# Cross-attention and binarized FFN: one run per partition for context and projection weights, and 128-row operands for the 16-row products

**Profile.** The page is one execution under the profiler, slowest core; times in us unless marked ns, Lnnn a source line. Parts: engine busy times, 40 slices in busy tenths (PEclk is TensorE's granted clock), DMA queues, the critical chain, the costliest instruction groups (busy, mean ns, idle before and its releaser), DMA issues.

```text
span 317.9 us, 6186 instructions
## 1 busy us (share of the span) xinstructions
PE 295.7 (93%) x2055; PEld 202.9 (64%) x2055; DVE 254.2 (80%) x578; ACT 273.2 (86%) x463; POOL 226.7 (71%) x364
## 2 busy tenths in 40 slices
PE   5789968759999999999999999999999999999994
PEld 4544745527676767676767676766676666667773
DVE  1479899969889989898989898968995867847353
ACT  2348976969999999999999999999999999898760
POOL 2068774978869999999999999975675648492431
PEclk9996558599999999999999999999999999999998
DMA  7595764984544757474757574717360806324211
GB/s 223 195 373 149 130 121 111 181 168 89 122 89 81 203 98 187 109 187 114 170 114 182 104 180 41 183 36 168 50 149 0 151 14 137 59 76 99 102 66 66
DMA packets 85183, 40.33 MB, mean 127 GB/s; under 512 B 77464, under 2 KB 80672, under 8 KB 85152
## 3 DMA queue, kind: packets, MB, share of 16 engines
q1 hardware_dynamic: 84240, 39.90, 54.0%
q10 hardware_dynamic: 912, 0.05, 0.2%
HBM read 12.80 MB, written 8.39 MB: 67 GB/s over the span
## 4 chain that ended last, share of the span: by engine, by line
PE 77%; DVE 8%; DMA 6%; POOL 3%; SPq 2%; ACT 2%; issue 2%; ACTq 0%; POOLq 0%; DVEq 0%
PE psZ L1466 34%; PE psY L1451 34%; PE psW L1427 4%; PE psW L1407 3%; DMA ctx_sb<-in_ctx 3%; DMA xT_lo<-w_sb 1%; DMA sgn1T<-h_hi 1%; POOL xh L494 1%; DVE st_raw L812 1%; DVE ctxT L852 1%; SPq L362 1%; POOL rstd L486 1%; PE psZ L1255 1%; PE psW L1255 1%; DVE x L935 1%
## 5 line engine op out<-in xcount | busy, mean ns | idle before, releaser
L945 DVE SCALAR_TENSOR_TENSOR h_lo<-psY,h_scale,h_hi 128x1024 f16<-128x1024 f32 x64 | 81.6, 1276 | 42.6 <-ACT h_hi L662 42.4
L1466 PE MATMUL psZ<-sgn2T,h_hi 128*128 128x256 f16 x512 | 113.5, 273 | 0.0
L1466 PE MATMUL psZ<-sgn2T,h_lo 128*128 128x256 f16 x512 | 113.5, 273 | 0.0
L1451 PE MATMUL psY<-xT_hi,sgn1T 128*128 128x512 f16 x256 | 97.1, 379 | 4.2 <-DVE h_lo L945 2.3
L1451 PE MATMUL psY<-xT_lo,sgn1T 128*128 128x512 f16 x256 | 97.0, 379 | 0.0
L653 ACT ACTIVATE psY<-psY,b_col,alpha1x 128x512 f32<-128x512 f32 x128 | 91.2, 747 | 6.7 <-PE psY L1451 5.4
L534 POOL TENSOR_TENSOR w_sb<-w_sb,x1b 128x256 f32<-128x256 f32 x62 | 45.3, 761 | 46.4 <-DVE w_sb L959 46.4
L662 ACT ACTIVATE h_hi<-psY,h_scale 128x1024 f16<-128x1024 f32 x64 | 71.1, 1111 | 4.3 <-PE psZ L1466 0.4
L1466 PEld LDWEIGHTS psZ<-sgn2T,h_hi 128*128 128x128 f16 x512 | 50.1, 98 | 9.6 <-issue 0.8
L1466 PEld LDWEIGHTS psZ<-sgn2T,h_lo 128*128 128x128 f16 x512 | 50.1, 98 | 8.9
L523 POOL TENSOR_TENSOR x1b<-x,b_bc 128x256 f32<-128x256 f32 x64 | 44.8, 732 | 2.0
(11 more groups left out here) (165 smaller groups left out, 425.2 us busy)
## 6 DMA issues: line engine op xcount, KB each, us to landing
out_x<-w_sb SPq DMA_DIRECT2D x15, 512.0 KB, 3.2
x_in<-in_x SPq DMA_DIRECT2D x4, 512.0 KB, 6.7
ctx_sb<-in_x SPq DMA_DIRECT2D x4, 512.0 KB, 3.9
w_sb<-in_L_ffn_w SPq DMA_DIRECT2D x2, 1024.0 KB, 7.6
wkq<-in_x SPq DMA_DIRECT2D x4, 512.0 KB, 4.5
ctx_sb<-in_ctx SPq DMA_DIRECT2D x1, 1024.0 KB, 9.0
wvv<-in_x SPq DMA_DIRECT2D x2, 512.0 KB, 3.8
vh_tile<-in_x SPq DMA_DIRECT2D x2, 512.0 KB, 4.4
```

What stands on the lines that cost most here:

```text
L945: nc.vector.scalar_tensor_tensor(out=h_lo[q][:, :, :], in0=psY[q % 2][:, :, :], scalar=h_scale[:, :], in1=h_hi[q][:, :, :], op0=ALU.mult, ...
L1451: last = nc.tensor.matmul(psY[q % 2][:, c % 2, :], sgn1T[:, c, k, :], part[b % 2][:, :, k, :], start=(n == 0), stop=(n == 2 * KD - 1))
L1466: last = nc.tensor.matmul(Z[n][:, (j % 2) * D:(j % 2 + 1) * D].rearrange("p (k t) -> p k t", k=KD), part[q][:, u, j * P:(j + 1) * P], sgn2 ...
```

**Old kernel.**

| what | before |
|---|---|
| median of three runs | 320.63 us |
| profiled execution, its time / its span | 320.09 us / 317.9 us |
| busy: TensorE / ScalarE / VectorE / GpSimd | 295.7 / 273.2 / 254.2 / 226.7 us |
| mean granted TensorE clock | 0.948 of full speed |
| load of Wk and of Wq, issue to landing (256 KB each) | 3.1 and 3.4 us |
| load of the context in the chain that ended last (1024 KB) | 8.95 us |
| first product of the loop begins | 64.94 us |

**Task.**

```python
# x: (16, 512, 256); ctx: (16, 64, 256); one attention head of width 16, all f32
q = layernorm(x) @ Wq;  k = ctx @ Wk;  v = ctx @ Wv
qh = q @ wq_h + bq_h;  kh = k @ wk_h + bk_h;  vh = v @ wv_h + bv_h
scores = where(mask, -1e9, qh @ kh.T / sqrt(16))
x = x + tile(softmax(scores) @ vh, 16) @ Wo
h = gelu(layernorm(x) @ binarized(w1).T + b1)      # 256 -> 1024
x = x + h @ binarized(w2).T + b2                   # 1024 -> 256
```

**Patch.** Wk, Wq, Wv, the three heads and the context are loaded with consecutive rows of DRAM on one partition, `(p k)` in place of `(k p)`. The order of the contracted rows changes with that, so the turns read their 128 columns with a stride of two elements, and the copies of the context and of the query side out of PSUM put the results back in order with strides. Besides, the operands of the 16-row products (`bq_rep`, `wqhT`, `wo_sum`, `khT`, `vh_tile`) get 128 rows, filled with zeros by GpSimd at the start, and the products contract over all 128.

```diff
-        bq_rep = sb("bq_rep", [HD, P])
+        bq_rep = sb("bq_rep", [P, P])
-        wqhT = sb("wqhT", [HD, D])
+        wqhT = sb("wqhT", [P, D])
-        wo_sum = sb("wo_sum", [V_AT + HD, D])
-        khT = sb("khT", [HD, B * SK])
+        wo_sum = sb("wo_sum", [P, D])
+        khT = sb("khT", [P, B * SK])
...
+        def tokens(tile, k, h):
+
+            return tile[:, k, :].rearrange("p (q n) -> p q n", n=KT)[:, :, h * (KT // NH):(h + 1) * (KT // NH)]
...
+            def paired_rows(w):
+                return w.rearrange("(p k) n -> p k n", p=P)
...
+            def load_paired(dst, src, name):
+                sp.dma_start(dst, paired_rows(src)).then_inc(loaded[name], 16)
...
-                             .rearrange("(n p) d -> p n d", p=P)).then_inc(loaded["ctx"], 16)
+                             .rearrange("(p n) d -> p n d", p=P)).then_inc(loaded["ctx"], 16)
...
-            load_w(wk_sb, Wk, "wk")
-            load_w(wq_sb, Wq, "wq")
+            load_paired(wk_sb, Wk, "wk")
+            load_paired(wq_sb, Wq, "wq")
...
-            load_w(wv_sb[:, :, :], Wv, "wv")
+            load_paired(wv_sb[:, :, :], Wv, "wv")
...
+            nc.gpsimd.memset(bq_rep[:, :], 0.0).then_inc(rows_zeroed, 1)
+            nc.gpsimd.memset(wqhT[:, :], 0.0).then_inc(rows_zeroed, 1)
+            nc.gpsimd.memset(wo_sum[:, :], 0.0).then_inc(rows_zeroed, 1)
+            nc.gpsimd.memset(khT[:, :], 0.0).then_inc(rows_zeroed, 1)
+            nc.gpsimd.memset(vh_tile[:, :, :, :], 0.0).then_inc(rows_zeroed, 1)
             pool.wait_ge(gaps_zeroed, 3)
+            pool.wait_ge(rows_zeroed, 5)
...
-            act.dma_start(kh_sb[:, :, :], wk_h.rearrange("(k p) h -> p k h", p=P)).then_inc(loaded["kq_heads"], 16)
+            act.dma_start(kh_sb[:, :, :], wk_h.rearrange("(p k) h -> p k h", p=P)).then_inc(loaded["kq_heads"], 16)
...
-                nc.scalar.activation(ctxT[:, 1, h * HALF:(h + 1) * HALF], W[h], ACT.Copy) \
+                nc.scalar.activation(tokens(ctxT, 1, h), W[h].rearrange("p (n q) -> p q n", q=P), ACT.Copy) \
...
-                nc.vector.tensor_copy(wqhT[:, :], Y[3][0:HD, 0:D]).then_inc(kq_heads_copied, 1)
+                nc.vector.tensor_copy(wqhT[0:HD, :].rearrange("h (c k) -> h k c", k=KD),
+                                      Y[3][0:HD, 0:D].rearrange("h (k c) -> h k c", k=KD)) \
+                    .then_inc(kq_heads_copied, 1)
...
-                nc.vector.tensor_copy(ctxT[:, 0, h * HALF:(h + 1) * HALF], Z[h]).then_inc(ctxT_copied[0], 1)
+                nc.vector.tensor_copy(tokens(ctxT, 0, h), Z[h].rearrange("p (n q) -> p q n", q=P)) \
+                    .then_inc(ctxT_copied[0], 1)
...
-                                                   w[:, m, k * P:(k + 1) * P], ident[:, :])
+                                                   w[:, m, :].rearrange("p (c k) -> p k c", k=KD)[:, k, :],
+                                                   ident[:, :])
...
-                                                       ctx_sb[:, h * (HALF // P) + t, k * P:(k + 1) * P],
+                                                       ctx_sb[:, h * (HALF // P) + t, :]
+                                                       .rearrange("p (c k) -> p k c", k=KD)[:, k, :],
...
-                                            vhT[V_AT:, 2 * n + m, :, :].rearrange("p h t -> p (h t)"),
-                                            wo_sum[V_AT:, :], start=True, stop=True)
+                                            vh_tile[:, 2 * n + m, :, :].rearrange("p h t -> p (h t)"),
+                                            wo_sum[:, :], start=True, stop=True)
```

More of the change, by code:

```diff
@@ L175, in xattn_ffn_kernel @@
         gaps_zeroed = sem("gaps_zeroed")
+        rows_zeroed = sem("rows_zeroed")
         sel_ready = sem("sel_ready")
@@ L563, in _ @@
         def _(act):
-            act.dma_start(kh_sb[:, :, :], wk_h.rearrange("(k p) h -> p k h", p=P)).then_inc(loaded["kq_heads"], 16)
-            act.dma_start(qh_sb[:, :, :], wq_h.rearrange("(k p) h -> p k h", p=P)).then_inc(loaded["kq_heads"], 16)
-            act.dma_start(vh_sb[:, :, :], wv_h.rearrange("(k p) h -> p k h", p=P)).then_inc(loaded["v_head"], 16)
+            act.dma_start(kh_sb[:, :, :], wk_h.rearrange("(p k) h -> p k h", p=P)).then_inc(loaded["kq_heads"], 16)
+            act.dma_start(qh_sb[:, :, :], wq_h.rearrange("(p k) h -> p k h", p=P)).then_inc(loaded["kq_heads"], 16)
+            act.dma_start(vh_sb[:, :, :], wv_h.rearrange("(p k) h -> p k h", p=P)).then_inc(loaded["v_head"], 16)
             for dst, src in ((bk_col[:, :], bk_h), (bv_col[V_AT:, :], bv_h), (bq_col[:, :], bq_h)):
@@ L674, in copy_values @@
                 act.wait_ge(khT_copied, n + 1)
+                act.wait_ge(rows_zeroed, 5)
                 for h in range(2):
@@ L1039, in copy_keys @@
                 dve.wait_ge(pe_kv, n + 1)
-                nc.vector.tensor_scalar(khT[:, n * HALF:(n + 1) * HALF], Y[n][0:HD, :],
+                dve.wait_ge(rows_zeroed, 4)
+                nc.vector.tensor_scalar(khT[0:HD, n * HALF:(n + 1) * HALF], Y[n][0:HD, :],
                                         bk_col[:, :], SCORE_SCALE, ALU.add, ALU.mult) \
@@ L1076, in copy_kq_heads @@
                 dve.wait_ge(pe_kq_heads, 1)
+                dve.wait_ge(rows_zeroed, 2)
                 nc.vector.tensor_copy(wkvh[:, :, 0:HD], Y[3][:, D:D + KD * HD]
                                       .rearrange("p (k h) -> p k h", k=KD)).then_inc(kq_heads_copied, 1)
-                nc.vector.tensor_copy(wqhT[:, :], Y[3][0:HD, 0:D]).then_inc(kq_heads_copied, 1)
+                nc.vector.tensor_copy(wqhT[0:HD, :].rearrange("h (c k) -> h k c", k=KD),
+                                      Y[3][0:HD, 0:D].rearrange("h (k c) -> h k c", k=KD)) \
+                    .then_inc(kq_heads_copied, 1)
             def copy_ctxT(h):
                 dve.wait_ge(pe_ctxT, h + 1)
-                nc.vector.tensor_copy(ctxT[:, 0, h * HALF:(h + 1) * HALF], Z[h]).then_inc(ctxT_copied[0], 1)
+                nc.vector.tensor_copy(tokens(ctxT, 0, h), Z[h].rearrange("p (n q) -> p q n", q=P)) \
+                    .then_inc(ctxT_copied[0], 1)
             def copy_v_head():
@@ L1092, in bias_bounds @@
                 dve.wait_ge(consts, 5)
-                nc.vector.tensor_scalar(bq_rep[:, :], ones[0:HD, :], bq_col[:, :], None,
+                dve.wait_ge(rows_zeroed, 1)
+                nc.vector.tensor_scalar(bq_rep[0:HD, :], ones[0:HD, :], bq_col[:, :], None,
                                         ALU.mult).then_inc(bq_ready, 1)
@@ L1111, in copy_wo_b1 @@
                 dve.wait_ge(pe_wo_b1, 1)
-                nc.vector.tensor_copy(wo_sum[V_AT:, :], Y[2][V_AT:V_AT + HD, 0:D]).then_inc(wo_copied, 1)
+                dve.wait_ge(rows_zeroed, 3)
+                nc.vector.tensor_copy(wo_sum[V_AT:V_AT + HD, :], Y[2][V_AT:V_AT + HD, 0:D]).then_inc(wo_copied, 1)
                 nc.vector.tensor_copy(b1_col[:, :], Y[2][:, D:D + C]).then_inc(b1_copied, 1)
@@ L1117, in magnitudes_w @@
                 dve.wait_ge(wo_copied, 1)
-                for col, src, at in ((2, wqhT[:, :], 0), (3, wo_sum[V_AT:, :], V_AT)):
+                for col, src, at in ((2, wqhT[0:HD, :], 0), (3, wo_sum[V_AT:V_AT + HD, :], V_AT)):
                     nc.vector.tensor_reduce(mags[at:at + HD, col:col + 1], src, AX.X, ALU.max,
```

**Outcome.** The edit cost 0.75% of the run time.

The changed kernel takes 322.78 us (median of 14 runs, 320.63 to 327.23), the kernel before, in 14 runs beside it, 320.01 us. The ratio is 1.0075 (95% interval 1.0049 to 1.0101): slower by 0.75%, about 2.4 us, where 318.6 us was forecast. The execution profiled here took 324.44 us, 1.7 us above that median, so its lines are read for where time goes, and the sizes are taken from the medians.

A forecast was written before the change was run, and what follows sets the result against it. The prediction took a chain of turns, copies and VectorE work to bound the start, and TensorE's f16 products the remaining 253 us. It summed 320.6 - 1.4 (longer runs) - 0.6 (128 rows) = 318.6 us, range 315.8 to 320.9.

The forecast's parts named there:

- The fills were said to cost nothing: At the start on GpSimd: five fills, some 4 us, fit where it is idle for 11.39 us, so no cost.
- The change was said to act only in the start: Only the stretch before the feed-forward loop's first product at 64.9 us changes; the remaining 253 us of TensorE products stay untouched.
- Faster products were said to take only VectorE's gaps: In the start, full rows may keep TensorE's clock up; VectorE holds the chain, its gaps total 1.26 us, 0.6 gained.
- The longer runs were said to bring 1.4 us through an earlier context: In the start, TensorE's 1.2 us context wait goes, Wk may bring 0.3; carried through the chain, about 1.4 us gained.
- The way to the other side: In the start, the 8-byte stride slows 24 context and weight turns, by about as much again, eating both gains: 322 us.

**Why the prediction was wrong.**

The main cause is the 128-row half, which slows GpSimd twice: its five fills move a break in GpSimd's program into a worse place, and its faster products let VectorE's split of x run into GpSimd's normalizing. With the longer runs alone the kernel took 319.70 us, with the 128 rows alone 322.94 us, with both 322.78 us, against 320.1 us before.

**The fills were said to cost nothing, because GpSimd is idle when they run.** This step failed. They do run in idle time: GpSimd still waits 7.48 us after them. But they make its program longer by five fills and a wait, and a short break that GpSimd takes in batch 3 of the loop moves with that, from behind the addition of b2 (0.23 us) to the front of it (0.43 us). The small operations behind it then fall under VectorE's split, and `rstd` takes 1.87 us instead of 1.16 us. From the addition ahead of the break to the subtraction that ScalarE's exponentials wait for, GpSimd needs 26.60 us (126.07 to 152.67) instead of 25.36 us (123.43 to 148.79); the second exponential waits 1.1 us for it, and the fourth store comes 17.12 us after the third instead of 15.87 us. The last addition is 1.85 us instead of 1.40 us, but in every run of the kernels with the fills on GpSimd the time is only 1.7 to 1.9 us longer than the span, in the others 2.2 to 2.3 us, so most of that is given back. Five fills that nobody reads, added to the kernel with the longer runs alone, bring all of it and take it from 319.70 to 321.38 us; moving the five fills to VectorE removes all of it and takes the changed kernel from 322.78 to 321.48 us. So this is worth 1.3 to 1.7 us. That the break is the loading of GpSimd's instructions is argued, not shown. One instruction queue moved 15 packets in the three kernels without the fills on GpSimd and 16 in all five with them; in the six profiles read for it one of its packets starts 0.6 to 1.2 us after the end of this break, and the last one stands inside the last addition with the fills (at 318.45 us in the changed kernel) and after the last instruction without them (at 318.80 us in the kernel before). But no profile names the engine that the queue serves. The Trainium skill, "Runtime: NRT & Kernel Launch", section "Instruction fetch mechanics", says that engines stream their instructions in blocks and that crossing a block is mostly hidden; if the break of 0.43 us is such a crossing, it was not hidden here, and the measurement decides.

**The change was said to act only in the start, and the 253 us of the loop to stay untouched.** This step failed with the one above: the jump arises between 126 and 153 us, in the loop.

**Faster products were said to take only VectorE's gaps, 0.6 us gained.** This step failed in its sign. The clock did stay at 1.00 between 24 and 32 us, and a gap did close: the 0.18 us that VectorE waited for TensorE's scores ahead of its split of batch 2 are gone. But counted from GpSimd's start on batch 2, that split now begins after 8.59 us with the 128 rows alone (33.41 - 24.82) instead of 8.97 us (35.41 - 26.44), while GpSimd is still normalizing batch 3. The other two profiles with 16 rows have 8.98 us, though without that wait, and the other three with 128 rows and VectorE's order unchanged 8.59 to 8.68 us. So the 128-row products bring the split forward; that they do it by the higher clock is argued, as no run changed the clock there alone. The normalizing takes 3.38 us instead of 2.16 us, ScalarE and the split of M wait for it, and VectorE idles 2.35 us instead of 0.60 us. Putting the row maximum ahead of the split, with nothing else changed, brought the normalizing to 2.33 us and the time from 322.78 to 321.22 us: 1.6 us. The Trainium skill, "GPSIMD Engine Reference", section "1. Specifications", says that GpSimd shares its SBUF interfaces with VectorE and contends with VectorE instructions that have two SBUF inputs. This split has two, and the trace agrees: while it runs, 1.21 us, the normalizing is longer by 1.22 us.

**The longer runs were said to bring 1.4 us through an earlier context.** By the medians the direction was right, and the size was too large. Alone they measured 0.9976 (0.9952 to 1.0001), some 0.8 us by the ratio and 0.4 us by the medians, and not clear of nothing. The size counted on the context being what the start waits for. It landed after 7.1 us instead of 8.95 us in that profile, but then the chain runs through the first x, which lands at 10.2 us and whose sums ScalarE takes ahead of its copy of the context. The strided turns were rightly counted as free: eight of them take 1.98 us against 1.97 us.

**The way to the other side was named as slower turns.** The time did go to that side, by another way. By its own figures this way was also priced too low: 3.7 us for 16 turns make 5.5 us for 24, which leads to 324 us and not to 322 us.

The parts do not add up exactly: by the medians -0.4, +1.3 to +1.7 and +1.6 us make 2.5 to 2.9 us, against 2.8 us by the two medians and 2.4 us by the ratio, and the interval of each kernel against the one before is 0.7 to 1.0 us to either side.

**What to carry to other kernels.**

Before an instruction is put into an engine's idle time, ask what it moves later on that engine: five idle fills cost 1.3 to 1.7 us some 120 us later. The less busy engine is not always the better place: the same fills cost less on VectorE, which is busy for 254.2 us of the span before the change, than on GpSimd, which is busy for 226.7 us. Where GpSimd and VectorE are both nearly full, look at pairs of their operations that pass each other by 0.2 us; speeding up a third engine can push them together, and exchanging two neighbouring VectorE operations can move the collision to an operation that less depends on: here GpSimd's next one then took 1.52 us instead of 0.61 us, and the kernel was 1.6 us faster all the same.

**What the runs showed that was not expected.**

TensorE's granted clock changes its level at different places from kernel to kernel, and mostly where it costs little: the kernel with the longer runs alone ran at 0.50 from 48 to 68 us, the first products of the loop among it, and was the fastest. In the profiled execution of the changed kernel alone the key and value products ran at 0.50 for most of their time and took 5.33 us instead of 3.63 us. The profiles of all six other kernels made from it show 1.00 there, among them two that are the changed kernel itself up to these products (TensorE kept busy ahead of the loop, the split moved back). So the drop is not needed for the loss; whether other executions of the changed kernel have it, one profile does not show.
